# Queries and keys of an attention stage stored in 3 transfers a half instead of 8, with another place for the store and the side work at the borders between halves

## What was changed

The scratch tensor is ordered part, dimension, head instead of head, part, dimension, and the columns of the query and key weights are reordered to match (once, on ScalarE). One half of queries and keys then goes out in three transfers (queries, three key parts, two key parts again) instead of eight. In front of groups 4, 8 and 12 the maxima begin at 0.08 of the group before instead of 0.30, the side work ends a group sooner (in front of groups 8 and 12), and the store is issued before the maximum rows. In front of groups 16 and 20 (the last stage) the maxima lie between 0.55 and 1.17 instead of 0.30 and 1.10, the side work ends at 0.33, and both halves of the maximum rows are issued before the store.

```diff
-STORES = (PARTS + KBLK) * 16
+STORES = 3 * 16
...
+        self.late = stage == 2
...
-        begin, end = (-1.0 + (BOUND_AT if g.hg == 0 else SOON_AT)), LATE_AT
+        late = g.late and g.hg == 0
+        begin, end = -1.0 + (BOUND_AT if late else SOON_AT), LAST_AT if late else LATE_AT
...
-SOON_AT, BOUND_AT, LATE_AT, TURN_AT = 0.08, 0.3, 0.1, 0.05
+SOON_AT, BOUND_AT, LATE_AT, LAST_AT, TURN_AT = 0.08, 0.55, 0.1, 0.17, 0.05
+FINISH_AT = 0.33
...
-    scratch = nc.dram_tensor("qk_parts", [2, B, H, KBLK, HD, S], BF16, kind="Internal")
+    scratch = nc.dram_tensor("qk_parts", [2, B, KBLK, HD, H, S], BF16, kind="Internal")
...
             if b == 0:
                 pe.wait_ge(s_wa, N_A * 16)
+                pe.wait_ge(s_order, 1)
             yield 2
-            yield from pe_qkv(pe, f"a{b}", a_w, b)
+            yield from pe_qkv(pe, f"a{b}", a_qk, a_w, b)
...
-                    if g.n and g.hg == 0 and e == 0:
-                        beside.finish()
...
+                    if ahead.hg == HG - 1 and m == 0:
+                        later = groups[ahead.n + 1] if ahead.n + 1 < len(groups) else None
+                        made = ahead.n > HG and later is not None
+                        if made and (ka == 0 if not later.late else cols / ahead.plan.columns >= FINISH_AT):
+                            beside.finish()
                     if ahead.hg == 0 and ka == 1 and m == 0:
+                        beside.finish()
                         beside.begin(windows.pop(0)(), 1.5)
                     beside.turn(ahead.plan.us / ahead.plan.turns)
-                    if ahead.hg == HG - 1 and ka == ahead.plan.chunk and m == 0:
-                        beside.finish()
...
-            nc.scalar.activation(f_qkv[:, :], bank[:, 0:3 * D], ACT.Copy, scale=f_n[:, 0:1])
+            nc.scalar.activation(by_dim(f_qkv), by_head(bank), ACT.Copy, scale=f_n[:, 0:1])
+            nc.scalar.activation(f_qkv[:, 2 * D:3 * D], bank[:, 2 * D:3 * D], ACT.Copy, scale=f_n[:, 0:1])
...
             act.wait_ge(s_wa, N_A * 16)
+            nc.scalar.copy(by_dim(a_qk), by_head(a_w)).then_inc(s_order, 1)
...
-                    for w in range(2):
-                        for blk in range(KBLK if w else PARTS):
-                            sp.dma_start(scratch[w, b, :, blk, :, t], QKP[b][:, w, blk % PARTS, t]).then_inc(s_stored[c], 16)
+                    for w, at, n in ((0, 0, PARTS), (1, 0, PARTS), (1, PARTS, KBLK - PARTS)):
+                        dst = scratch[w, b, at:at + n, :, :, t].rearrange("a d h t -> (d h) a t")
+                        sp.dma_start(dst, QKP[b][:, w, 0:n, t]).then_inc(s_stored[c], 16)
...
             for g in groups[1:]:
+                later = groups[g.n + 1] if g.n + 1 < len(groups) else None
+                if later is not None and later.hg == 0 and not later.late:
+                    store(stage_no(later.stage, later.b), later.b)
                 rows(g, 0)
-                later = groups[g.n + 1] if g.n + 1 < len(groups) else None
-                if later is not None and later.hg == 0:
+                if later is not None and later.hg == 0 and later.late:
+                    rows(g, 1)
                     store(stage_no(later.stage, later.b), later.b)
-                    rows(g, 1)
                     load(later, 0)
                     load(later, 1)
```

More of the change, by code:

```diff
@@ L281, in program @@
         a_w = sb("a_qkv_w", [P, 3 * D])
+        a_qk = sb("a_qk_w", [P, 2 * D])
         a_bc = sb("a_qk_b", [P, 2])
@@ L350, in program @@
         s_pstep, s_dstep = sem("pool_step"), sem("dve_step")
-        s_wready = sem("weights_ready")
+        s_wready, s_order = sem("weights_ready"), sem("a_columns_ordered")
         s_out = sem("out_stored")
@@ L377, in program, with by_head, by_dim @@
         groups, steps, events = schedule()
+        def by_head(w):
+            return w[:, 0:2 * D].rearrange("p (i h d) -> p i d h", i=2, d=HD)
+        def by_dim(w):
+            return w[:, 0:2 * D].rearrange("p (i d h) -> p i d h", i=2, d=HD)
         def tiles_of(b):
@@ L510, in pe_rows, with pe_qkv @@
             mm.then_inc(D_RING.full, 1)
-        def pe_qkv(pe, tag, w, b):
+        def pe_qkv(pe, tag, w_qk, w, b):
             for c in range(CPB):
@@ L516, in pe_qkv @@
                     bank = A_RING.fill(pe, f"{tag} qk")
-                    nc.tensor.matmul(bank[:, :], w[:, i * D:(i + 1) * D], HT[:, chunk(b, c)],
+                    nc.tensor.matmul(bank[:, :], w_qk[:, i * D:(i + 1) * D], HT[:, chunk(b, c)],
                                      start=True, stop=True).then_inc(A_RING.full, 1)
@@ L656, in pe_before_loop @@
             yield 1.5
-            yield from pe_qkv(pe, tag, f_qkv, b)
+            yield from pe_qkv(pe, tag, f_qkv, f_qkv, b)
         def pe_after_a(pe, b, evacuated):
@@ L1041, in _ @@
             for i in range(2):
-                load(a_bc[:, i:i + 1], col("L0_attn_a_qkv_b", slice(i * D, (i + 1) * D)))
+                bias = ins["L0_attn_a_qkv_b"][i * D:(i + 1) * D].rearrange("(h d a) -> d h a", d=HD, a=1)
+                act.dma_start(a_bc[:, i:i + 1], bias, allow_slow_non_contiguous=True).then_inc(s_wa, 16)
             load(a_bv[:, :], row("L0_attn_a_qkv_b", slice(2 * D, 3 * D)))
@@ L1437, in load @@
                     for w, dst, blk in ((0, QA[g.par][:, half, :, :], 0), (1, KA[g.par][:, :, t], k0)):
-                        src = scratch[w, g.b, h0, blk:blk + PARTS, :, t]
+                        src = scratch[w, g.b, blk:blk + PARTS, :, h0, t]
                         sp.dma_start(dst[k0 * PARTS * HD:(k0 + 1) * PARTS * HD, :, :],
-                                     src.rearrange("h a d t -> (a d) h t")).then_inc(s_load[g.par][half], 16)
+                                     src.rearrange("a d h t -> (a d) h t")).then_inc(s_load[g.par][half], 16)
             def rows(g, half):
```

## The computation

```python
x = L0_attn_a_x                                     # [2, 1024, 128]
x = x + attn_a(layernorm(x))                        # local + latent, gated
x = x + ffn(layernorm(x))                           # causal attention, then gated up/down
x = x + attn_b(layernorm(x))                        # attention over channels
x = x + ffn(layernorm(x))

# the token attention in ffn; attn_a has a window of 128 instead of the triangle
qkv = (x @ qkv_w.T).reshape(b, s, 3, H, hd).transpose(2, 0, 3, 1, 4)
q, k, v = (qkv[0], qkv[1], qkv[2])
a = jnp.einsum('bhqd,bhkd->bhqk', q, k) * hd ** (-0.5)
mask = jnp.triu(jnp.ones((s, s), dtype=bool), 1)
a = jax.nn.softmax(jnp.where(mask, -1000000000.0, a), axis=-1)
out = jnp.einsum('bhqk,bhkd->bhqd', a, v).transpose(0, 2, 1, 3).reshape(b, s, d)
```

## The kernel as it stood

| | |
|---|---|
| time, median of 2 runs | 1148.61 us (1144.82 to 1152.4) |
| profiled execution | 1140.93 us, span 1139.2 us, mean granted TensorE clock 0.881 |
| TensorE busy | 973.0 us (85%) |
| VectorE busy | 678.4 us (60%) |
| ScalarE busy | 507.4 us (45%) |
| chain that ended last | PE 52%, DVE 21%, issue 15%, SPq 5%, DMA 3%, ACT 2% |
| of it the issuing of the store (line 1425) | 3% |

### One profiled run, no edit

The page is one execution under the profiler, slowest core; times in us unless marked ns, Lnnn a source line. Parts: engine busy times, 40 slices in busy tenths (PEclk is TensorE's granted clock), DMA queues, the critical chain, the costliest instruction groups (busy, mean ns, idle before and its releaser), DMA issues.

```text
span 1139.2 us, 16995 instructions
## 1 busy us (share of the span) xinstructions
PE 973.0 (85%) x6769; PEld 485.5 (43%) x6769; DVE 678.4 (60%) x1199; ACT 507.4 (45%) x934; POOL 100.3 (9%) x114
## 2 busy tenths in 40 slices
PE   4599898996988998989898859898989598999967
PEld 2256455452343443344554423434444243454335
DVE  6475645763677764675646736756567377466433
ACT  4234342462244665444334544444456354446731
POOL 5013100030002000010000300100103001000010
PEclk9789798897578998798888978889899698899997
DMA  4514041114000123000000040000000400001000
GB/s 97 119 41 127 22 118 43 43 43 117 21 23 21 32 68 83 22 22 22 22 22 22 1 117 22 23 21 22 22 22 1 116 22 22 21 23 43 20 1 19
DMA packets 55727, 47.98 MB, mean 42 GB/s; under 512 B 8600, under 2 KB 55392, under 8 KB 55520
## 3 DMA queue, kind: packets, MB, share of 16 engines
q1 hardware_dynamic: 53776, 46.34, 15.6%
q10 hardware_dynamic: 1872, 0.55, 0.3%
HBM read 32.81 MB, written 13.63 MB: 41 GB/s over the span
## 4 chain that ended last, share of the span: by engine, by line
PE 52%; DVE 21%; issue 15%; SPq 5%; DMA 3%; ACT 2%; POOL 1%; POOLq 0%; DVEq 0%; ACTq 0%
PE pv_bank L487 11%; PE max_bank L436 10%; DVE neg_max L1085 10%; PE score_bank L463 8%; PE max_bank L443 4%; SPq L1425 3%; PE score_bank L468 3%; DMA k_rows<-qk_parts 2%; PE max_bank L509 2%; PE max_bank L709 2%; PE max_bank L693 2%; PE max_bank L648 2%; DVE stats L1098 2%; PE score_bank L499 1%; SPq L1439 1%
## 5 line engine op out<-in xcount | busy, mean ns | idle before, releaser
L874 ACT ACTIVATE probs<-score_bank 128x512 f32<-128x512 f32 (+1 forms) x728 | 400.1, 581 | 479.0 <-PE score_bank L468 318.1
L1085 DVE TENSOR_REDUCE neg_max<-max_bank 128x1 f32<-128x768 f32 (+7 forms) x416 | 426.8, 1046 | 281.7 <-PE max_bank L443 280.1
L436 PE MATMUL max_bank<-k_rows,q_rows 72*128 72x256 bf16 (+3 forms) x1024 | 247.1, 343 | 83.5 <-DVE neg_max L1085 44.6
L463 PE MATMUL score_bank<-q_rows,k_rows 74*128 74x512 bf16 (+3 forms) x1056 | 279.7, 331 | 18.9 <-DMA q_rows<-neg_max_rows 17.7
L487 PE MATMUL pv_bank<-probs,v_all 128*9 128x512 f32 (+3 forms) x2112 | 222.9, 497 | 0.4 <-ACT probs L874 0.2
L463 PEld LDWEIGHTS score_bank<-q_rows,k_rows 74*128 74x128 bf16 x1056 | 94.6, 103 | 194.5 <-issue 78.6
L436 PEld LDWEIGHTS max_bank<-k_rows,q_rows 72*128 72x128 bf16 x1024 | 90.2, 105 | 187.2 <-DVE neg_max L1085 74.1
L443 PE MATMUL max_bank<-causal_n,ident_b 128*128 128x128 bf16 (+1 forms) x448 | 94.4, 248 | 0.0
L1499 POOL TENSOR_TENSOR nscale<-spread,neg_half 128x8 f32<-128x8 f32 x12 | 19.8, 1650 | 824.1 <-DVE spread L1293 448.5
L468 PE MATMUL score_bank<-causal_t,ident_b 128*128 128x128 bf16 (+2 forms) x352 | 88.1, 250 | 0.0
L443 PEld LDWEIGHTS max_bank<-causal_n,ident_b 128*128 128x128 bf16 x448 | 47.5, 107 | 53.4 <-issue 17.4
(11 more groups left out here) (207 smaller groups left out, 793.8 us busy)
## 6 DMA issues: line engine op xcount, KB each, us to landing
q_rows<-qk_parts SPq DMA_DIRECT2D x144, 96.0 KB
k_rows<-qk_parts SPq DMA_DIRECT2D x144, 96.0 KB
qk_parts<-qk_split SPq DMA_DIRECT2D x96, 128.0 KB, 2.4
b_qkv_w<-L_attn_b_w_qkv SPq DMA_DIRECT2D x1, 1536.0 KB, 6.7
x<-L_attn_a_x SPq DMA_DIRECT2D x2, 512.0 KB, 5.7
out<-x SPq DMA_DIRECT2D x2, 512.0 KB, 3.2
q_rows<-neg_max_rows SPq DMA_DIRECT2D x48, 8.0 KB
b_out_w<-L_attn_b_w_out SPq DMA_DIRECT2D x1, 512.0 KB, 7.5
```

Of the source, the lines that this page charges most:

```text
L436: mm = nc.tensor.matmul(bank[:, at + k:at + k + w], QA[g.par][0:KROWS, qb // HQ, j, qb % HQ * P:(qb % HQ + 1) * P], KA[g.par][0:KROWS, j, ...
L463: mm = nc.tensor.matmul(bank[:, at:at + nq], KA[g.par][:, j, kb * P:(kb + 1) * P], QA[g.par][:, c, j, q0 - c * CH:q0 - c * CH + nq], start ...
L874: nc.scalar.activation(PR[:, half + heads[0]:half + heads[0] + nh, 0:nq], bank[:, 0:nh * nq].rearrange("p (h q) -> p h q", h=nh), ACT.Exp, ...
L1085: v.tensor_reduce(nmax[:, heads[0]:heads[0] + nh, qb], src[:, :, 0:nk], AX.X, ALU.max, negate=True).then_inc(D_RING.empty, 1)
```

## Expected

TensorE was taken as the busy engine, standing still at borders for storing and loading query and key parts. 1148.6 - 31.7 (waits) - 6 (clock) + 7 (squeezed maxima 6, weight reordering under 1) = 1118 us, between 1102 and 1138.

## Timing with the edit

Change in run time: -6.0%.

| | before | after |
|---|---|---|
| time, median of 2 runs each | 1148.61 us | 1080.12 us (1078.2 to 1082.03) |
| ratio | | 0.9404, 95% interval 0.9252 to 0.9555 |
| profiled execution's span | 1139.2 us | 1076.4 us |
| TensorE busy, same 6769 matmuls | 973.0 us | 939.9 us |
| TensorE idle (span less busy) | 166.2 us | 136.5 us |

More executions later gave medians of 1140.95 us (19 executions on one chip) and 1148.66 us (7 on another) for the kernel before and 1082.08 us (4, on the second chip) for the kernel after, so the gain is 68.5 us in the table and 66.6 us on the second chip. An execution over 1.5% longer than the fastest of its kernel counts as slow: all ratios here use fast executions alone, all medians use every execution. The prediction was 1118 us, between 1102 and 1138.

A forecast was written before the change was run, and what follows sets the result against it.

The forecast's parts named there:

- The store in six transfers takes 5 us to issue: At a border, six transfers two or three times larger, same bytes, issue in some 5 us instead of 11.51 us.
- The waits fall by 31.7 us: TensorE's waits at the start and borders: 17.7 us for maximum rows and 14 for key rows go.
- The part ahead of the first group: TensorE's key-row wait at the kernel's start: some 4 of 10.0 us go.
- the key-row waits at the two borders of the last stage: Before groups 16 and 20: loads some 4 us sooner, first maximum asked later, perhaps 2 to 3 us left.
- The squeezed maxima of the last stage cost 6 us: Maxima of two groups, squeezed from 0.80 into 0.62 of a group, crowd VectorE, which holds TensorE up: 6 us.
- The clock gives back 6 us: Shorter waits give back perhaps 2 us at each of three borders, 6 in all.
- The clock falls behind a wait: After each long wait TensorE ran at a granted clock of 0.50 for 7 us or more.
- The 17.7 us of waits for maximum rows go because of the queue's order: At the two last borders the maximum rows no longer stand behind the store in the queue, removing 17.7 us.

The follow-up runs named there:

- run 348: Not a follow-up run: "run" is a verb here, groups 16 and 20 of the kernel after execute 348 matmuls in the window instead of 339.

## Looking back

### Why the prediction was wrong

The main cause of the outcome: the kernel fell from 1139.2 to 1076.4 us (profiled executions) because TensorE idled 29.7 us less and, which was nearly all left out of the forecast, ran the same 6769 matmuls in 33.1 us less, 939.9 instead of 973.0 us, since it was granted its full 2.4 GHz for more of the time (mean clock 0.923 instead of 0.881). The largest part of that second half that a run isolates comes from where the maxima lie, the matmul tiles from which VectorE takes a group's row maxima, for the first group of a new half of a stage (a border) in the first two stages: they now begin at 0.08 of the group before instead of at 0.30. With these places alone put back to 0.30 the kernel took 1106.1 us against 1082.1 us, medians of four executions each, whose ranges don't overlap; in the two that were profiled the idle time was the same (136.6 against 136.0 us) and the busy time 32.9 us longer.

- *The store in six transfers takes 5 us to issue.* Right. It took 5.2 to 6.0 us instead of 10.3 to 11.5 for the same 2 MB. About half of that isn't the number of transfers: with sixteen transfers of 128 KB into the newly ordered scratch tensor the store took 7.7 to 8.7 us. The Trainium skill, page "DMA: Bandwidth & Descriptors", section "Bandwidth", has larger transfers come nearer to the peak rate in its table of loads; for these stores the trace agrees in direction, with 5.2 us for six transfers of 256 and 384 KB against 7.7 us for sixteen of 128 KB in the same order.
- *The waits fall by 31.7 us.* Right in the sum, in part by luck: the waits for key rows and for maximum rows fell from 49.9 to 18.3 us, by 31.6. The part ahead of the first group was put at 4 us and was 3.6 (10.0 to 6.4). But the key-row waits at the two borders of the last stage, of which 2 to 3 us were to be left, stayed at 3.2 and 3.3 us (3.6 and 3.4 before), and the borders of the first two stages made up for it (8.1 to 1.4 us at one).
- *The squeezed maxima of the last stage cost 6 us.* Right in size by luck, wrong in kind. The two groups that hold them at their start went from 59.7 to 63.0 and 62.9 us, but they now run 348 matmuls instead of 339 in that time, work that the two groups before them no longer have. Only 2.7 of the 6.5 us are idle time, and the waits for VectorE's row maxima, whose crowding was priced, were 43.8 us over the span after 44.6.
- *The clock gives back 6 us.* This is the step that failed. The term was 6 and the busy time fell by 33.1 us. The forecast looked for the clock's loss only in the microseconds behind a long wait, where the trace showed 0.50, and priced three such places at 2 us each. But four groups beside the borders of the first two stages had a mean granted clock of 0.64 to 0.78 over their 35 to 54 us, and three of the four held no wait for a DMA of more than 2.9 us. In the fourth, the clock came back after an 8.1 us wait and fell to 0.50 again for 30.7 us, with TensorE busy for 30.1 of them and no wait for a DMA. These four groups took 175.1 us before and 140.1 after, 23.7 of the 35.0 us being busy time.
- *The clock falls behind a wait.* Only part of the story. With matmuls of no use run in the waits of the kernel before, it got faster, 1124.39 against 1140.95 us, though it had more to do; that gave back some 14 us of busy time. But with the shorter store alone, which cut the two waits from 49.9 to 35.1 us, the busy time over the span didn't fall (976.5 against 973.0 us), and the 11.6 us that it gained are no more than those of the waits. The Trainium skill, page "TensorE: Matmul & The Clock Gate", section "HAM oscillation — how this bites in real kernels", has the clock fall in a wait for a DMA, so that the work behind it starts slow. The run with the filled waits agrees, 0.76 to 0.91 in one group; the run with the maxima put back to 0.30 shows beside it a loss of 32.9 us of busy time with no more idle time than the kernel after.
- *The 17.7 us of waits for maximum rows go because of the queue's order.* Only in part: with the shorter store alone, in the old order, they fell to 8.1 us. With the borders of the last stage put back (order, places of the maxima and end of the side work together) 8.0 us of them came back and the kernel took 14.9 us longer by the medians; the order by itself was not tested.

What stays open: why the clock falls with the maxima at 0.30 and not at 0.08. The runs show that it does, and that more idle time in total is not the reason; what in the mix of work decides it was not isolated. Where the 32.9 us lie is that of one execution each: 18.9 are in five groups near the borders of the first two stages, one of which the edit doesn't touch (3.1 us), and the rest lies mostly in groups with unchanged work and may be chance. In the comparison of before and after, too, 5.9 us fell in such a group. With the transfers made small again the kernel took 1095.62 us, so the other parts of the change move the clock as well (busy time 952.6 us, 12.7 above the kernel after).

### What to carry to other kernels

Where the granted clock is below 1 in a stretch, split the gain that you expect into idle time and busy time of TensorE and price the second by rows over the whole stretch, not only just behind the waits: here it was the larger half (33.1 of 62.8 us). A schedule that starts some work earlier and spreads it can be worth more than the wait that it was meant for (24.0 us here), and one run with the start alone moved back shows which of the two it was. Time that is won only by a higher clock need not shorten the kernel: in two groups the clock rose by 0.08 and 0.12 and the group's length changed by about 1 us or less.

### What was not expected of the hardware

Executions of one and the same kernel differ by their clock: the kernel before took from 1126.09 us (mean granted clock 0.893) to 1152.46 us (0.875) in 19 executions on one chip, and the kernel after from 1071.75 (0.929) to 1098.09 us (0.903). A group with the same matmuls and idle time can come out at either of two lengths: group 13 took 68.8 us at a clock of 0.85 before and 62.9 us at 0.95 after, with 412 and 413 matmuls in it and 7.1 us idle in both. Either kernel spread over some 26 us, so a smaller difference between two single executions says little.

TensorE can stay at the lower clock while it is busy: in the kernel before it ran 30.7 us at a granted 0.50, busy for 30.10 of them. And the order of the tensor in device memory alone changed how fast transfers of one size are issued: the sixteen of 128 KB in the first store of the kernel took 10.3 us with the scratch tensor by head and 7.7 us with it by part and dimension.
